# Attention scores of one head per product on a quarter of TensorE's rows, in place of two heads with zeros

**Trace summary.** How to read it: one execution, slowest core, us unless ns; L and a number is a source line. 1 busy time by engine, 2 the same in 40 slices (tenths; PEclk the granted TensorE clock), 3 DMA queues, 4 the chain that set the end, 5 groups by cost and what they waited for, 6 DMA issues and landing times.

```text
span 535.6 us, 14465 instructions
## 1 busy us (share of the span) xinstructions
PE 474.7 (89%) x5504; PEld 401.5 (75%) x5504; DVE 340.2 (64%) x783; ACT 269.6 (50%) x586; POOL 306.5 (57%) x649
## 2 busy tenths in 40 slices
PE   0566665999999999999999999999999999889977
PEld 0555555777987789778977798878977897669866
DVE  4468555777677775777577767777577756733431
ACT  2355454666456653665356645665366635540330
POOL 1445555777557765677467755776567746730340
PEclk9997767999999999999999999999999999989999
DMA  6067444443443444644453344444453444300101
GB/s 215 0 159 174 84 87 88 81 72 70 82 99 62 78 82 82 108 71 80 81 119 71 68 79 103 62 81 80 83 109 67 80 80 100 59 3 1 39 0 40
DMA packets 117083, 42.58 MB, mean 79 GB/s; under 512 B 102944, under 2 KB 116256, under 8 KB 117024
## 3 DMA queue, kind: packets, MB, share of 16 engines
q1 hardware_dynamic: 112800, 37.50, 36.9%
q10 hardware_dynamic: 4224, 4.19, 2.3%
HBM read 12.32 MB, written 4.19 MB: 31 GB/s over the span
## 4 chain that ended last, share of the span: by engine, by line
PE 53%; DVE 21%; issue 8%; ACT 8%; POOL 4%; DMA 2%; SPq 2%; DVEq 0%; ACTq 0%
PE bank L297 16%; PE bank L299 14%; PE bank L298 14%; DVE hb L690 5%; DVE hb L685 3%; ACT hb L511 3%; DVE qk L614 3%; DVE yn L660 2%; PE bank L363 2%; PE bank L348 2%; DVE q L624 2%; ACT oT L500 2%; DMA kT<-kz 2%; PE bank L373 1%; ACT h_hi L515 1%
## 5 line engine op out<-in xcount | busy, mean ns | idle before, releaser
L776 POOL TENSOR_TENSOR h_lo<-hb,h_hi 128x512 fp32r<-128x512 f32 x64 | 82.2, 1285 | 59.3 <-ACT h_hi L515 59.3
L297 PE MATMUL bank<-yT_hi,wup_hi 128*128 128x512 f32 x256 | 105.4, 412 | 0.0
L298 PE MATMUL bank<-yT_lo,wup_hi 128*128 128x512 f32 x256 | 102.0, 398 | 0.0
L299 PE MATMUL bank<-yT_hi,wup_lo 128*128 128x512 f32 x256 | 101.6, 397 | 0.0
L461 ACT ACTIVATE p<-bank 128x512 f32<-128x512 f32 x128 | 69.4, 597 | 22.3 <-PE bank L348 21.4
L297 PE MATMUL bank<-wdn_hi,h_hi 128*128 128x256 f32 x256 | 74.1, 289 | 4.8 <-issue 4.8
L297 PE MATMUL bank<-wqkv_hi,tT_hi 128*128 128x256 f32 x192 | 64.2, 334 | 11.4 <-DVE yT_lo L666 6.0
L685 DVE SCALAR_TENSOR_TENSOR hb<-hb,bank 128x512 f32<-128x512 f32 x64 | 44.0, 687 | 45.9 <-ACT hb L511 45.8
L299 PE MATMUL bank<-wdn_hi,h_lo 128*128 128x256 f32 x256 | 71.9, 281 | 0.0
L298 PE MATMUL bank<-wdn_lo,h_hi 128*128 128x256 f32 x256 | 71.8, 281 | 0.0
L767 POOL TENSOR_TENSOR kz<-qk,kz 128x256 f16<-128x256 f32 x64 | 47.3, 757 | 31.9 <-ACT kz L494 31.9
(11 more groups left out here) (69 smaller groups left out, 953.0 us busy)
## 6 DMA issues: line engine op xcount, KB each, us to landing
xbuf<-x SPq DMA_DIRECT2D x32, 128.0 KB, 2.1
cbuf<-ctx_in SPq DMA_DIRECT2D x32, 128.0 KB, 2.2
out<-obuf ACTq DMA_DIRECT2D x8, 512.0 KB, 2.9
stage<-w_up SPq DMA_DIRECT2D x4, 512.0 KB, 4.7
kT<-kz SPq DMA_TRANSPOSE x64, 4.4
stage<-w_down SPq DMA_DIRECT2D x2, 512.0 KB, 4.9
stage<-w_qkv SPq DMA_DIRECT2D x2, 384.0 KB, 3.6
qT<-q SPq DMA_TRANSPOSE x32, 3.3
```

Source lines behind the costliest of these rows:

```text
L297: mm(o, lh, rh, start=first, stop=False)
L298: mm(o, lh, rl, start=False, stop=False)
L299: return mm(o, ll, rh, start=False, stop=last)
L776: g.tensor_tensor(h_lo[:, c, :], hb[:, c % 3, :], h_hi[:, c, :].bitcast(F32), ALU.subtract).then_inc(S["h_lo_done"], 1)
```

**Old kernel.**

| | us |
|---|---|
| time, median of 3 | 538.13 (537.24 to 540.28) |
| the profiled execution | 537.76 |
| its span | 535.6 |
| TensorE products (PE), busy | 474.7 (89%) |
| TensorE weight loads (PEld), busy | 401.5 (75%) |
| VectorE (DVE), busy | 340.2 (64%) |
| GpSimd (POOL), busy | 306.5 (57%) |
| ScalarE (ACT), busy | 269.6 (50%) |

**Task.**

```python
q, k, v = heads(layernorm(x) @ Wq.T), heads(ctx @ Wk.T), heads(ctx @ Wv.T)   # k and v interleaved
q, k = rmsnorm(q), rmsnorm(k)                         # over the 8 elements of a head
attn = softmax(einsum("bhnd,bhmd->bhnm", q, k) * 8 ** -0.5)
x = x + tanh(g_attn) * concat_heads(attn @ v)
y = layernorm(x)
x = x + tanh(g_ffn) * ((silu(y @ Wgate.T) * (y @ Wup.T)) @ Wdown.T)
```

**Patch.** Each score product now takes one head: 32 rows against 64 key columns, without zeros. A round has 32 products instead of 16; their 32-row groups are taken in the order 0, 3, 1, 2, and the output goes to the half of the PSUM bank's partitions that belongs to the head (even or odd), so the layout of the scores stays. k is kept in the layout of q, `k4`, 1024 elements a row instead of 2048 with zeros: the memset of the zeros falls away, ScalarE and GpSimd write k in one instruction instead of two, and one transposing DMA takes the place of two. That DMA has a wait of its own for the scores of the pair before.

```diff
--- before.py
+++ after.py
@@ -158,11 +158,10 @@
 
         q4 = sb("q4", [P, HEADS, 4, HD], F16)
 
-        kz_flat = sb("kz", [P, GRP_T * 2 * 2 * 2 * KROW], F16)
-        kz = kz_flat[:, :].rearrange("p (g a u z c d) -> p g a u z c d", a=2, u=2, z=2, c=4, d=HD)
+        k4 = sb("k4", [P, HEADS, 4, HD], F16)
         qT = sb("qT", [P, GRP_T, 2, SEQ], F16)
 
-        kT = sb("kT", [P, 2, GRP_T, 2, SEQ], F16)
+        kT = sb("kT", [P, GRP_T, 2, SEQ], F16)
         vz_flat = sb("vz", [P, 2 * HEADS // 2 * 2 * 2 * VW])
         vz = vz_flat[:, :].rearrange("p (u t b a c) -> p u t b a c", u=2, b=2, a=2, c=VW)
         p32 = sb("p32", [P, ROUNDS, 2, 512])
@@ -183,14 +182,7 @@
         v_ps = tr_ps[:, 0:DIM]
         y_ps = tr_ps[:, DIM:2 * DIM]
 
-        def kz_rows(low, a):
-
-            return kz[:, :, a, :, a, 2 * low:2 * low + 2, :]
-
-        def k32(a):
-
-            k = qk32[:, DIM:2 * DIM].rearrange("p (g u a d) -> p g u a d", u=2, a=2, d=HD)
-            return k[:, :, :, a, :].unsqueeze(3).broadcast_to([P, GRP_T, 2, 2, HD])
+        k32 = qk32[:, DIM:2 * DIM].rearrange("p (h d) -> p h d", d=HD).unsqueeze(2).broadcast_to([P, HEADS, 2, HD])
 
         def ffn_bank(piece):
 
@@ -198,7 +190,7 @@
             return ffn_ps[(n if kind == "D" else GROUP + 2 * n + (kind == "U")) % 3]
 
         names = """x_in0 x_in1 x_in2 x_in3 c_in0 c_in1 c_in2 c_in3 w_in0 w_in1 gate_in out_stored
-            zeroed kz_zeroed ident_made const_made w_hi w_lo tanh_g gate_half
+            zeroed ident_made const_made w_hi w_lo tanh_g gate_half
             bn1 mv1_done ve1_done rstd1_done xn_done tr_done tT_hi_done tT_lo_done qk_done v_done
             sq_done ss_done half_ms_done seeded newton nt1 nt2 nt3 norm_done hi_q hi_k lo_q lo_k qT_done kT_done
             v_taken s_done p_done pv_done oT_done o_done rinv_done attn_done x1_done bn2 mv2_done ve2_done rstd2_done yn_done
@@ -259,10 +251,9 @@
             def flip_k(s):
 
                 sp.wait_ge(S["lo_k"], s.done())
-                for b in range(2):
-                    rows = slice(SEQ * b, SEQ * (b + 1))
-                    sp.dma_start(kT[:, b, :, :, :].rearrange("p g a m -> p (g a) m"), kz_flat[rows, :],
-                                 transpose=True).then_inc(S["kT_done"], 16)
+                wait(sp, S["s_done"], s.done(1, ROUNDS))
+                sp.dma_start(kT[:, :, :, :].rearrange("p g b m -> p g (b m)"), k4[:, :, :, :].rearrange("p h c d -> p (h c d)"),
+                             transpose=True).then_inc(S["kT_done"], 16)
 
             def emit(s):
                 if s.grp > 0:
@@ -335,17 +326,17 @@
 
                 if r == 0:
                     pe.wait_ge(S["qT_done"], s.done(0, 16))
-                    pe.wait_ge(S["kT_done"], s.done(0, 32))
+                    pe.wait_ge(S["kT_done"], s.done(0, 16))
                     wait(pe, S["p_done"], s.done(1, 2 * ROUNDS))
                 else:
                     pe.wait_ge(S["p_done"], s.part(2, 2 * ROUNDS))
                 for tt in range(TPR):
                     g = TPR * r + tt
                     for b in range(2):
-                        for u in range(2):
-                            rows = slice(SEQ * u, SEQ * (u + 1))
-                            o = s_ps[u][:, :].rearrange("p (t b n) -> p t b n", t=TPR, b=2)
-                            last = mm(o[:, tt, b, :], kT[rows, b, g, :, :].rearrange("p a m -> p (a m)"), qT[rows, g, b, :], start=True, stop=True)
+                        for i in (0, 3, 1, 2):
+                            rows, u, a = slice(KROW * i, KROW * (i + 1)), i // 2, i % 2
+                            o = s_ps[u][SEQ * a:SEQ * (a + 1), :].rearrange("p (t b n) -> p t b n", t=TPR, b=2)
+                            last = mm(o[:, tt, b, :], kT[rows, g, b, :], qT[rows, g, b, :], start=True, stop=True)
                 last.then_inc(S["s_done"], 1)
 
             def attend(s, r):
@@ -489,10 +480,8 @@
             def k_high(s):
 
                 act.wait_ge(S["norm_done"], s.done())
-                wait(act, S["kT_done"], s.done(1, 32))
-                for a in range(2):
-                    last = nc.scalar.activation(kz_rows(0, a), k32(a), ACT.Copy)
-                last.then_inc(S["hi_k"], 1)
+                wait(act, S["kT_done"], s.done(1, 16))
+                nc.scalar.activation(k4[:, :, 0:2, :], k32, ACT.Copy).then_inc(S["hi_k"], 1)
 
             def take_oT(s):
 
@@ -546,7 +535,6 @@
                 split_more(s)
                 ffn_event(s.back(2), 5)
 
-            act.wait_ge(S["kz_zeroed"], 1)
             slots(act, emit)
             act.wait_ge(S["out_stored"], 16 * GROUPS)
 
@@ -554,7 +542,6 @@
         @block.vector
         def _(dve):
             v = nc.vector
-            v.memset(kz_flat[:, :], 0.0).then_inc(S["kz_zeroed"], 1)
             v.memset(one_and_half[:, :], 1.5)
             v.memset(neg_half[:, :], -0.5).then_inc(S["const_made"], 1)
 
@@ -763,9 +750,7 @@
             def k_low(s):
 
                 pool.wait_ge(S["hi_k"], s.done())
-                for a in range(2):
-                    last = g.tensor_tensor(kz_rows(1, a), k32(a), kz_rows(0, a), ALU.subtract)
-                last.then_inc(S["lo_k"], 1)
+                g.tensor_tensor(k4[:, :, 2:4, :], k32, k4[:, :, 0:2, :], ALU.subtract).then_inc(S["lo_k"], 1)
 
             def h_rest(s, i):
                 piece = s.pieces()[i]
```

**Effect.** Slower: a run takes 1.6% more time than it did.

The changed kernel took 547.98 us (546.6 to 549.63) against 539.2 us (537.24 to 542.21): 1.0159 times the time before, 95% interval 1.0100 to 1.0218. It is slower by 9 us. The profiled execution has a span of 547.8 us against 535.6, and a mean granted clock of 0.948 against 0.971.

A forecast was written before the change was run, and what follows sets the result against it. TensorE was taken to bound the steady part: 538 us plus 11 for added products minus 2 for the first pair's kT transfer gave 547, shaded to 546 us, 80% range 534 to 556.

The forecast's parts named there:

- The price of the added products: Score rounds on TensorE: 16 more load-product pairs at 14 ns, 0.22 us a round, 11 us over 50 of 64 rounds.
- The way to the other side that the forecast named: Score products: 15 ns is column streaming through two row groups; four halve it to about 7 ns, giving 535 us; faster 0.22.
- TensorE bounds the steady part: Steady part: TensorE busy 68.5 and 68.7 of 70 us, so added products are paid and shorter work elsewhere hardly pays back.
- The wait for k: Ahead of the scores: TensorE idle for the DMA of kT only 1.8 us in all, so little to win back.
- 2 us saved at the first pair: First pair's kT transfer, 4.55 us in flight: one DMA of half the data instead of two may save 2 us.
- The halved work on k: Halved ScalarE and GpSimd instructions and the dropped zeroing: counted as nothing, since TensorE is busy meanwhile.

**Why the time came out as forecast, and for another reason.**

The prediction was that the time rises by about 8 us, because TensorE is the bound and 16 further products a round cost 14 ns each. The time rose by 9 us, but not by that step.

- **The main cause is the supply of instructions behind the loop's jumps.** A program is brought in by transfers of 16 KB; the stop came at the same product with the loop's head moved 128 and 384 instructions on from its old place, so its blocks are 256 instructions long. The longer program ahead of the loop moved the loop's head to about 50 instructions ahead of a block's end. TensorE then ran 25 products with their weight loads, stood idle for 3.33 us at the first jump and 2.90 us at the second, and worked at 1.2 GHz for 3 to 7 us behind each. In each stop the trace has one such transfer, and TensorE resumed 1.5 us behind its end. The score rounds lost 5.15 and 5.72 us there, 10.9 us together. With the head moved on by 64 instructions that do nothing, the changed kernel took 541.5 us, 1.0024 times the time before (0.9991 to 1.0058); moved by 128 it took 540.1 us. So the stop is worth 6.5 to 7.9 us in the medians. In the profiled executions the spans differ by 9.2 and 9.6 us, and the rest of the 10.9 us is found: moved by 64, the last pair gave back 1.3 us less, and moved by 128, the rounds up to the sixth pair were 3.9 us later and the end 2.7 us shorter. The kernel before, moved by 128, took 555.0 us, with the same stop behind the same 25th product. Whether there is a stop follows the place of the loop, not the kind of product.
- **The price of the added products was mis-sized.** The forecast took 14 ns for a weight load with its product, since no faster pair had been seen, and so 0.22 us more for a round and 11 us in all. Measured, the pairs of 32 rows start 8 ns apart, and a round in the steady part takes 0.02 to 0.03 us more: at most 2 us for 64 rounds. The way to the other side that the forecast named, in which the old 15 ns were the streaming of columns through two row groups and four row groups halve it, fits this spacing; no run tests that reason by itself. The two main errors, 9 us too much for the products and nothing for the jumps, cancelled: the forecast met the time by luck.
- **That TensorE bounds the steady part holds.** In the kernel before it was busy for 68.5 to 68.7 of 70 us, and with its loop's head moved by 64 instructions the changed kernel shows 68.6 to 69.0 in the same 70 us stretches. So an idle time of TensorE is paid in full there, and with more than its length, since the clock falls behind it.
- **The wait for k was larger than the forecast read it.** It took 1.8 us in all for the idle time of TensorE ahead of the scores, and counted 2 us saved at the first pair. In the kernel before, the score products stood idle for this transfer 1.1 us under its name and 5.4 us more under the name "issue": the transfer landed about 0.1 us ahead of the scores of the first six pairs and of the last one. All of it is gone in the changed kernel. The last pair kept the gain: 2.4 us of idle time and 1.4 us of lower clock behind it, 3.8 us that the forecast did not have. Against them stand 2.7 us of lower clock at the very end.
- **At the start the saving did not last.** The first score round starts 0.9 us earlier and that of the second pair 1.9 us earlier. By the sixth pair this had turned into 1.4 us later, in the changed kernel and within 0.2 us in the one moved by 64. VectorE's normalization ahead of the feed-forward part (yn), for which TensorE waits there, took 1.24 us instead of 0.76 in the first four pairs: 1.9 of these 3.3 us. It ended 0.15 us behind the one long instruction with which GpSimd now writes the low part of k. No run isolates this, and the rest is open.
- **The halved work on k was worth nothing in the steady part, as reckoned, and cost something at the start.** GpSimd writes the low part of k in one instruction of 1,420 ns instead of two of 757 ns, and the share of the transfers on the main queue fell from 36.9% to 24.4%. In the steady part TensorE was busy meanwhile; at the start VectorE paid for the longer instruction, as just said.

What the Trainium skill says of branches is borne out: in "Runtime: NRT & Kernel Launch", section "Instruction fetch mechanics", a taken branch breaks the sequential fetching. Even the good place shows 0.3 to 0.7 us of idle TensorE at each jump. Whether 3 us more come behind that was decided here by the place of the loop in its blocks.

**What to carry to other kernels.**

Look at the slots behind a loop's jump in the trace of every change that adds or removes instructions ahead of or inside a loop: idle time marked "issue" in the middle of a run of products that wait for nothing is a sign of a program that has not arrived. Ahead of an instruction that does wait, "issue" can be a transfer: lay the time of its landing beside it, as the 5.4 us for k show. Before a change is judged by its time, shift the loop's head by some dozens of instructions that do nothing; in this case that alone moved the changed kernel by 6 to 8 us, as much as the change seemed to cost. And the smallest spacing seen in a trace is an upper bound for the spacing that an engine can reach, not its limit.

**What the runs showed of the hardware.**

- Products of 32 rows by 64 columns in four row groups start 8 ns apart, each with its own weight load, against 15 ns for products of 64 rows by 128 columns in two. The Trainium skill, "TensorE: Matmul & The Clock Gate", section "Back-to-back issue gap", gives about 25 ns as a floor for small products; this trace shows less than a third of it where they go to different parts of the array.
- A stop of 3 us at a jump cost the score rounds 4.5 to 5.7 us, since the granted clock fell to 1.2 GHz for 3 to 7 us when TensorE resumed.
- An instruction of VectorE (yn, 128x256) took 0.41 us in the last two pairs, where GpSimd did not work on k; beside such an instruction it ended 0.15 us behind that one's end, at 0.76 us in the first pairs before and 1.24 us after.
- A met wait isn't free: 128 of them at the head of the program delayed TensorE's first work from 11.6 to 16.8 us in the kernel before, which is at least 40 ns each.
